# Gates for four batches at a time, and a head norm with one inverse root

### What is the reference?

```python
# q = layernorm(x); k = v = ctx
ig = qkv @ igate_kernel + igate_bias
fg = qkv @ fgate_kernel + fgate_bias
cs = cumsum(log_sigmoid(fg))
log_D = where(tril, cs[s] - cs[t] + ig[t], -inf)
m = max(log_D, axis=t)
D = exp(log_D - m)
C = (q @ k.T / sqrt(32)) * D
n = maximum(abs(sum(C, t)), exp(-m))
h = (C / (n + 1e-6)) @ v
h = (h - mean(h)) * rsqrt(var(h) + 1e-6) * weight      # per head
x = x + tanh(g_xattn) * h
z = layernorm(x)
x = x + tanh(g_ffn) * int8_product(z, rhs)             # scales per row and per column
```

### What does the change do?

Gates are made for four batches (a quad) at once: the gate tiles have twice as many columns, the chain runs once per quad instead of once per pair, and its stages lie earlier. Ten batches of c_in, q_row, qT and kT are kept instead of four. The exponent operands of a pair are copied by six transfers instead of twelve, at another place of the sync queue's step. On GpSimd the decay products stand earlier in the step. The head gain is exp(-0.5 ln(ss/32 + eps n^2)), with n^2 from ScalarE; the reciprocal, its square, the sum with epsilon and the last product are gone, and the floor of n is bounded by one more operation per quad.

```diff
-AHEAD, BEHIND = 5, 3
+LONG = 10
+BLOCKS = 3
+QUAD = 4
+AHEAD, BEHIND = 10, 3
...
 # sync queue
-            def exponent_operands(b, p):
+            def exponent_operands(b):
...
-                sp.wait_ge(part_done[p], pair_of(b).count())
+                for p in range(PARTS):
+                    sp.wait_ge(part_done[p], quad_of(b).count())
                 wait(sp, arg_made[HIGH1], b + -3)
...
+                for p in range(PARTS):
+                    sp.dma_start(arg_rhs[ROW_M + p:ROW_M + p + 1, slot].rearrange("o n g i -> o n (g i)"),
+                                 parts[heads, p, S:]).then_inc(arg_loaded[slot], 16)
+                rows = slice(ROW_A, ROW_A + PARTS * 2 * NH)
+                for half, quarter in ((0, 0), (1, UPPER_LOW)):
+                    sp.dma_start(arg_lhs[rows, slot, LOW, HALF * half:HALF * (half + 1)],
+                                 parts[heads, :, HALF * quarter:HALF * (quarter + 1)])\
+                      .then_inc(arg_loaded[slot], 16)
+                sp.dma_start(arg_lhs[rows, slot, HIGH0:].rearrange("n g j -> n (g j)"), parts[heads, :, 0:S])\
+                  .then_inc(arg_loaded[slot], 16)
...
             def step(k):
-                load_x(k + 7)
-                exponent_operands(k + 1, 1)
-                exponent_operands(k + 1, 2)
-                load_ctx(k + 5)
-                q_blocks(k + 3)
-                exponent_operands(k + 2, 0)
+                load_x(k + 12)
+                load_ctx(k + 9)
+                q_blocks(k + 2)
                 store(k + -3)
                 load_residual(k)
+                exponent_operands(k + 1)
...
 # GpSimd
             def step(k):
                 weigh_heads(k)
+                decayed_q(k + 2)
                 residual(k)
+                decayed_k(k + 2)
                 output(k + -2)
                 split_first(k + 3)
                 split_rest(k + 3)
                 split_second(k + 3)
                 values(k + 4)
-                decayed_q(k + 3)
-                decayed_k(k + 3)
                 split_third(k + 3)
...
 # ScalarE
+            def norm_squared(b):
+                if b.exists():
+                    act.wait_ge(n_max_done, b.count())
+                    wait(act, h_var_done, b + -1)
+                    act.activation(n_sq[:, :], n_max[:, :, :].rearrange("p t h -> p (t h)"), ACT.Square,
+                                   bias=eps_norm[:, :]).then_inc(n_sq_done, 1)
...
-            def head_istd(b):
+            def head_gain(b):
...
-                    act.activation(h_istd[:, :], h_ln[:, :], ACT.Exp, scale=-0.5).then_inc(h_istd_done, 1)
+                    act.activation(h_gain[:, :, :, :].rearrange("p t g h -> p (t g h)"), h_ln[:, :], ACT.Exp,
+                                   scale=-0.5).then_inc(h_gain_done, 1)
...
 # VectorE: norm_eps, norm_inverse, norm_square and head_gain are gone
             def head_variance(b):
...
-                    dve.scalar_tensor_tensor(h_var[:, :], ss[:, :, :, :].rearrange("p t g h -> p (t g h)"),
-                                             1.0 / DH, n_inv2[:, :], ALU.mult, ALU.mult).then_inc(h_var_done, 1)
+                    dve.scalar_tensor_tensor(h_var[:, :], n_sq[:, :], DH * HEAD_EPS,
+                                             ss[:, :, :, :].rearrange("p t g h -> p (t g h)"),
+                                             ALU.mult, ALU.add).then_inc(h_var_done, 1)
```

More of the change, by code:

```diff
@@ L25 @@
 LOW, HIGH0, HIGH1 = range(GROUPS)
-ROW_M, ROW_M_UPPER, ROW_A = 0, PARTS, 2 * PARTS
+QUARTERS = T * 2
+UPPER_LOW = 3
+ROW_M, ROW_A = 0, PARTS
 ROW_MASK = ROW_A + PARTS * 2 * NH
@@ L125, in flamingo_program @@
         lin = sb("lin", [P, T, E])
-        G = 2 * NH
+        G = QUAD * NH
         pre = sb("pre", [P, S])
[L129 to L138, removed]
+        gates = sb("gates", [P, T, QUAD, 2 * NH])
+        f_abs = sb("f_abs", [P, T, QUAD, NH])
+        f_exp = sb("f_exp", [P, T, QUAD, NH])
+        f_one = sb("f_one", [P, T, QUAD, NH])
+        f_log = sb("f_log", [P, T, QUAD, NH])
+        f_res = sb("f_res", [P, T, QUAD, NH])
+        f_min = sb("f_min", [P, T, QUAD, NH])
+        lf = sb("lf", [P, T, QUAD, NH])
+        cs = sb("cs", [P, T, QUAD, NH])
+        neg_a = sb("neg_a", [P, T, QUAD, NH])
         a_m = sb("a_m", [G, 2 * S])
@@ L205, in flamingo_program, with __init__, quad_of, starts_quad @@
         class At:
-            def __init__(self, eng, turn, n0, rate, values):
-                self.eng, self.turn, self.n0, self.rate, self.values = eng, turn, n0, rate, values
+            def __init__(self, n, total):
+                self.n, self.total = n, total
             def __add__(self, d):
-                return At(self.eng, self.turn, self.n0 + d, self.rate, self.values)
+                return At(self.n + d, self.total)
             def exists(self):
[L214 to L222, removed]
+                return 0 <= self.n < self.total
             def count(self):
-                return self.scaled(self.rate, self.n0 + 1)
+                return self.n + 1
+        def quad_of(b):
+            return At(b.n // QUAD, B // QUAD)
         def pair_of(b):
-            return At(b.eng, b.turn, b.n0 // 2, SLOTS // 2, b.values)
+            return At(b.n // 2, B // 2)
+        def starts_quad(b):
+            return b.n % QUAD == 0 and b.exists()
         def starts_pair(b):
-            return b.n0 % 2 == 0 and b.exists()
+            return b.n % 2 == 0 and b.exists()
         def wait(eng, semaphore, at):
@@ L243, in wait_last, with run_steps @@
                     return wait(eng, semaphore, at)
[L245 to L254, removed]
         def wait_dma(eng, semaphores, at, copies=1):
             if at.exists():
-                eng.wait_ge(semaphores[at.n0 % len(semaphores)], dma_count(semaphores, at, copies))
-        def run_steps(eng, step, before={}):
+                n = len(semaphores)
+                eng.wait_ge(semaphores[at.n % n], 16 * copies * (at.n // n + 1))
+        def run_steps(step, before={}):
             for k in range(-AHEAD, B + BEHIND):
@@ L265, in run_steps @@
                     before[k]()
-                step(At(eng, None, k, SLOTS, {}))
+                step(At(k, B))
         def dram(rows, at):
-            n = at.n0 if at.turn is None else at.turn * SLOTS + at.n0
-            return rows[:, bass.ds(n, 1)].rearrange("p b t e -> p (b t) e")
+            return rows[:, at.n]
         block = stack.enter_context(nc.Block())
@@ L277, in load @@
             def load(rows, dst, sems, at):
-                sp.dma_start(dst[:, at.n0 % SLOTS], dram(rows, at)).then_inc(sems[at.n0 % SLOTS], 16)
-            zero = At(sp, None, 0, SLOTS, {})
+                slot = at.n % len(sems)
+                sp.dma_start(dst[:, slot], dram(rows, at)).then_inc(sems[slot], 16)
+            zero = At(0, B)
             load(x_rows, x_in, x_loaded, zero)
@@ L304, in _ @@
                 sp.dma_start(arg_rhs[:, parity], c_rhs.bitcast(BF16)).then_inc(arg_in, 16)
-            def exponent_operands(b, p):
+            def exponent_operands(b):
                 if not starts_pair(b):
                     return
-                slot = pair_of(b).n0 % 2
-                if b.turn is None and b.n0 == 0:
+                pair = pair_of(b)
+                slot, heads = pair.n % 2, slice(2 * NH * (pair.n % 2), 2 * NH * (pair.n % 2 + 1))
+                if b.n == 0:
                     sp.wait_ge(arg_in, 4 * 16)
-                sp.wait_ge(part_done[p], pair_of(b).count())
+                for p in range(PARTS):
+                    sp.wait_ge(part_done[p], quad_of(b).count())
@@ L314, in exponent_operands @@
                 wait(sp, arg_made[HIGH1], b + -3)
[L315 to L320, removed]
@@ L391, in output @@
                     pool.wait_ge(z_done, b.count())
-                    rows = res[:, b.n0 % SLOTS]
+                    rows = res[:, b.n % SLOTS]
                     pool.tensor_tensor(rows, rows, lin[:, :, :], ALU.add).then_inc(out_done, 1)
@@ L398, in decayed_q @@
                     pool.wait_ge(q_rows_done, b.count())
-                    pool.wait_ge(decay_col_kept, pair_of(b).count())
+                    pool.wait_ge(decay_col_kept, quad_of(b).count())
                     wait(pool, state_made, b + -1)
@@ L414, in decayed_k, with last_pair_loaded @@
                         k_dec[:, :].rearrange("p (h d) -> p h d", d=DH),
-                        c_in[:, b.n0 % SLOTS, 0].rearrange("p (h d) -> p h d", d=DH),
-                        decay_col[:, pair_of(b).n0 % 2, 1, b.n0 % 2].unsqueeze(2).to_broadcast([P, NH, DH]),
+                        c_in[:, b.n % LONG, 0].rearrange("p (h d) -> p h d", d=DH),
+                        decay_col[:, quad_of(b).n % 2, 1, b.n % QUAD].unsqueeze(2).to_broadcast([P, NH, DH]),
                         ALU.mult).then_inc(k_dec_done, 1)
+            def last_pair_loaded(b):
+                return pair_of(b) + -1
             def split_first(b):
```

(126 more changed lines are left out.)

448 lines of the change are left out of this document (210 added, 238 removed).

### What did one profiled run look like?

One profiled execution on the slowest core, in us unless ns is written; L12 is line 12 of the kernel. 1 busy time (PEld: TensorE's weight loads), 2 busy tenths in 40 slices (PEclk: granted clock), 3 DMA queues, 4 the chain that ended last, 5 costly groups with the idle time before them and its releaser, 6 DMA issues.

```text
span 470.0 us, 13531 instructions
## 1 busy us (share of the span) xinstructions
PE 368.0 (78%) x4268; PEld 267.1 (57%) x4268; DVE 379.1 (81%) x1169; ACT 310.6 (66%) x819; POOL 256.2 (55%) x264
## 2 busy tenths in 40 slices
PE   1657979887888889887988978898888888977711
PEld 1444757565666656665666656565656566655500
DVE  2531749999898969998899989798999989686983
ACT  4623748676867858685768778686877786564541
POOL 8042344748393636657393846466573939364432
PEclk9997989999998989998999999899999999898965
DMA  5934032333425241434325252503343241311121
GB/s 156 262 84 120 20 115 68 98 112 93 140 73 159 71 133 36 128 100 116 115 74 159 72 160 70 148 21 118 111 117 116 70 118 51 91 51 48 45 67 45
DMA packets 51085, 46.44 MB, mean 99 GB/s; under 512 B 12404, under 2 KB 46558, under 8 KB 51016
## 3 DMA queue, kind: packets, MB, share of 16 engines
q1 hardware_dynamic: 51016, 45.59, 33.2%
HBM read 27.80 MB, written 8.39 MB: 77 GB/s over the span
## 4 chain that ended last, share of the span: by engine, by line
SPq 31%; issue 29%; DVE 12%; PE 11%; DMA 9%; POOL 5%; ACT 1%; DVEq 0%; POOLq 0%
SPq L317 7%; SPq L319 6%; SPq L321 6%; PE qk_ps L1150 6%; DMA arg_rhs<-parts 5%; SPq L323 4%; SPq L278 4%; DVE neg_a L884 3%; PE arg_ps L1131 3%; DMA x_in<-x 3%; POOL parts L425 2%; DVE z_scale L996 2%; SPq L329 2%; DVE z_amax L990 1%; DVE lin L1022 1%
## 5 line engine op out<-in xcount | busy, mean ns | idle before, releaser
L1150 PE MATMUL qk_ps<-q_blk,kT 128*128 128x256 f32 (+1 forms) x512 | 110.5, 419 | 0.0
L469 POOL TENSOR_TENSOR y<-y,w_head 128x512 f32<-128x512 f32 x32 | 40.8, 1274 | 107.5 <-DVE y L981 107.5
L1150 PEld LDWEIGHTS qk_ps<-q_blk,kT 128*128 128x128 f32 (+1 forms) x512 | 70.1, 178 | 17.5 <-issue 4.0
L551 ACT ACTIVATE d_sb<-arg_ps 128x512 f32<-128x512 f32 x96 | 56.8, 591 | 34.4 <-PE arg_ps L1131 34.2
L830 DVE TENSOR_TENSOR c_sb<-d_sb,qk_ps 128x512 f32<-128x512 f32 x96 | 64.3, 669 | 9.7 <-PE qk_ps L1150 9.3
L1131 PE MATMUL arg_ps<-arg_rhs,arg_lhs 117*128 117x512 bf16 x96 | 39.8, 415 | 30.8 <-DMA arg_rhs<-parts 30.8
L1176 PE MATMUL u_ps<-c_sb,v_row 64*32 64x64 f32 (+1 forms) x2048 | 49.3, 224 | 8.8 <-DVE c_sb L830 8.8
L425 POOL TENSOR_SCALAR parts<-a_m 16x512 bf16<-16x512 f32 x16 | 9.8, 610 | 81.7 <-issue 62.3
L1176 PEld LDWEIGHTS u_ps<-c_sb,v_row 64*32 64x32 f32 (+1 forms) x2048 | 34.3, 107 | 22.6 <-DVE c_sb L830 11.3
L393 POOL TENSOR_TENSOR res<-res,lin 128x512 f32<-128x512 f32 x32 | 40.9, 1279 | 9.1 <-DVE lin L1022 9.1
L477 POOL TENSOR_TENSOR res<-res,y 128x512 f32<-128x512 f32 x32 | 41.1, 1285 | 7.5 <-DMA res<-x 5.3
(11 more groups left out here) (117 smaller groups left out, 912.3 us busy)
## 6 DMA issues: line engine op xcount, KB each, us to landing
x_in<-x SPq DMA_DIRECT2D x32, 256.0 KB, 3.2
c_in<-ctx SPq DMA_DIRECT2D x32, 256.0 KB, 3.8
q_blk<-qT SPq DMA_DIRECT2D x128, 64.0 KB, 2.6
res<-x SPq DMA_DIRECT2D x32, 256.0 KB, 2.9
out<-res SPq DMA_DIRECT2D x32, 256.0 KB, 2.4
arg_rhs<-c_rhs SPq DMA_DIRECT2D x2, 702.0 KB
arg_lhs<-parts SPq DMA_DIRECT2D x48, 4.0 KB, 2.1
arg_lhs<-parts SPq DMA_DIRECT2D x48, 8.0 KB, 1.8
```

The lines of the kernel that those rows point to most:

```text
L469: pool.tensor_tensor(y_rows, y_rows, w_head[:, :].unsqueeze(1).to_broadcast([P, T, E]), ALU.mult).then_inc(y_weighted, 1)
L551: act.activation(d_sb[:, i], arg_ps[:, :, :], ACT.Exp).then_inc(exp_done[i], 1)
L1150: return pe.matmul(bank[keys, heads], kT[:, b.n0 % SLOTS, n, t, keys], q_blk[:, b.n0 % SLOTS, :, c:c + HALF], start=True, stop=True)
```

### How fast was the old version?

| what | before |
|---|---|
| median of the runs | 469.46 us |
| the profiled execution, its time | 472.86 us |
| the profiled execution, its span in the trace | 470.0 us |
| TensorE busy | 368.0 us (78%) |
| VectorE busy | 379.1 us (81%) |
| ScalarE busy | 310.6 us (66%) |
| GpSimd busy | 256.2 us (55%) |
| chain that ended last, share of the sync queue | 31% |
| granted TensorE clock, mean | 0.945 |

### What did the forecast say?

Late operand copies behind the store were to bound the loop: steps of about 17.5 and 11 us, 28 or a little more per pair, 3 more than now; sixteen pairs add nearly 50 us, giving 512 us, range 478 to 530.

### What happened to the run time?

The edit cost 19.1% of the run time.

The changed kernel takes 562.19 us (median of 4 runs, 557.31 to 564.09) against 471.81 us for the kernel before in the same comparison: the ratio is 1.1906, 95% interval 1.1775 to 1.2037. The span of its profiled execution is 560.2 us, where it was 470.0.

The account below looks back on a forecast made before the run.

Parts of the forecast that it names:

- The chain to the operands: Sync queue to TensorE: GpSimd's add ends at 5.2 us, store, residual load and six copies make 10.0, landing 11.7 instead of 5.6.
- the right step: VectorE's step for each pair's first batch, claimed to lengthen to about 17.5 us because operand copies wait behind the store.
- The strongest other way: Steady loop: operands land in time, VectorE alone sets about 22.5 us per pair, kernel near 432 us; faster given 0.20.
- the saving: VectorE: four fewer small head-norm operations per batch and half the gate operations and splits, about 2 us of a pair.
- the step of the other batch: VectorE's step for the batch of a pair that is not its first, claimed to take about 11 us.
- 1.3 us in front of the store: GpSimd: two decay products of about 0.65 us each now stand before the output add that the store awaits.
- the prologue: Start of the kernel: claimed longer, but set against the shorter tail, with no size given.
- the first batch's 17.5 us: VectorE's step for a pair's first batch: landing at 11.7 us plus 6.3 to the end, less a little slack.
- a square of 0.40 us: VectorE's head norm: the time cited for one of the four small operations per batch that the change removes.

### Why was the prediction right about the way and wrong about the size?

**The main cause of the 90 us.** The copies of a pair's exponent operands were put behind a store in the sync queue's order, and that store waits for GpSimd's output add of an older batch. In the step read from the trace the operands had been split by 282.87 us and the queue was free from 283.3, but the copies left at 291.9, and TensorE stood until 297.0. In the 14 pairs with such a wait VectorE's step for the first batch took 17.7 us on the mean instead of 12.9, which is about 68 of the 73 us that the steady loop lost. Moving the one call ahead of the store, with nothing else changed, brought the kernel from 562 to 497 us; with two GpSimd products moved back too, the same move is worth 81 us (528.8 to 447.9). Putting only the copies of the old kernel behind its store took that kernel from 472.4 to 616.5 us.

**The chain to the operands was right.** The prediction added up the add's end, two issues, six copies and the landing to 11.7 us into the step; TensorE starts on them after 11.3 us on the mean (11.0 to 11.9). It also named the right step, the first of a pair, and the right way. The strongest other way, that the operands would land in time so that VectorE alone bounds the kernel at 432 us, did not happen as the change stands; with the copies and the two products both put back in their old order it nearly did, at 447.9 us, 17 us of them from the longer start. (Its 22.5 us a pair are 2.5 below the 25.0 of the kernel before, where the saving had been put at 2.)

**What failed first: the step of the other batch, forecast at about 11 us.** It took 13.1 us on the mean (11.8 to 13.9): 2.1 us in each of 14 pairs, 29 us of the miss of 50. The reason is that the two decay products on GpSimd (queries and keys times a decay) were priced only as 1.3 us in front of the store. They also feed the state product, which TensorE makes in its list ahead of the gate products, the basis rows (from which the head norm is made) and the next exponents. The change makes them a batch later, so they hold TensorE in nearly every step (30 waits, 49.2 us in all) and not once in a pair. With the products alone moved back those waits were gone, the two steps took 17.3 and 11.2 us, and the kernel 528.8 us, 33 us less. The same move gave 49 us once the copies were in place (497.0 to 447.9); in the old kernel, late decay products alone cost about 47 us (519.1 against 472.4). This is the second cause, and it was missing from the sum.

**What was waved through: the prologue.** A longer start and a shorter tail were set against each other. Batch 0 reaches its first absmax at 90.3 us instead of 73.2, and the time after the last one is the same 10 us, so 17 us are lost, and they stay lost (90.35 us) when the copies and the products are put back in order. They are a third of the miss. What makes the start longer was not tried apart; the lead is ten batches instead of five, and TensorE waits 16.07 us in it for the fifth ctx tile.

**What came out right in part by luck: the first batch's 17.5 us.** It took 17.7, but two errors cancel in it. TensorE started on the operands 0.4 us earlier than the sum had it, and from there to the end of the step it took 6.4 us on the mean, where the sum took 5.8, the 6.3 of the kernel before less some slack. In nine of the 14 waiting steps the first eight score products took 1.98 us instead of 1.08, and there this part took 6.7 to 7.5 us; in the other five it took 5.3 to 5.4. In one such stretch (326.66 to 330.00) the granted clock was 0.50, behind 6.26 us in which TensorE had 0.98 us of matmuls. A smaller slip: the row shown for the small VectorE operations, a square of 0.40 us, is a long one of its kind (0.27 us on the mean in the kernel before).

**What the change itself is worth.** With both orders mended the quads and the new norm take 447.9 us, 21.4 us below the 469.4 of the kernel before in that comparison, and the steady loop, from batch 0 to batch 31, takes 344.8 us (90.35 to 435.12) instead of 386.5. The new norm alone, in the old kernel, gives 0.8%; TensorE's waits for the operands stayed there (28.8 us against 30.8). What the quads give without the norm was not run. So the expected gain was there; two moves of order inside the same change took 114 us from it.

### What carries over to other kernels?

In a queue that issues in program order, the place of a transfer is a dependency: ask of each entry what the entries before it wait for, and put transfers whose data is ready ahead of those that wait for the end of a step. When an operation is moved later to be just in time, follow its result into every engine's list, not only to the entry that names it; two products of 0.6 us made one batch later cost the old kernel 47 us over 32 batches (519.1 against 472.4). And a change that helps and a change of order are better timed apart: here a steady loop 41.7 us shorter was hidden under a loss of 114.

### What did the runs show of the hardware that was not expected?

TensorE's clock makes waits dearer than they look, and not only long ones. In the old kernel with late decay products the waits before the state product are at most 2.9 us each, 52 us in all, and the mean granted clock still fell from 0.98 to 0.90. Behind two waits of 1.29 and 1.06 us it was 0.50 from 232.95 to 238.90 us, and the basis rows there took 2.13 us instead of 1.12. How much of the 47 us is the clock and how much the waits was not tried apart.

The second surprise is that of 29 us of small VectorE operations taken out of the old kernel, only 2 to 6 us were gained. The waits for the operands stayed, and other tiny operations grew, since they are held until GpSimd's operation ends (the variance of the head norm took 175 ns on the mean and then 403). VectorE's busy time is therefore not its work alone: the same 969 instructions were busy for 334.8 us as the change stands and for 354.1 us with both orders mended.
